# Layer 0 of a two-layer LoRA kernel: another order of loads and products in the first chunk, and another spread of the weight splits over the chunks

## The edit

1. Ahead of everything, TensorE multiplies zeros: VectorE clears `hg_hi`, and TensorE does 8 matmuls of 512 columns with it into a bank that is not read.
2. A is loaded right after the first slice of x and the router's weights, and its 12 matmuls for chunk 0 are interleaved with the router's, slice by slice.
3. W lies as four blocks of output columns in memory; each is loaded, given its identity, split and waited for by itself. The language numbers are loaded from ScalarE's queue.
4. In chunk 0 the logits are turned between the splits of W, and B's lo part is split after the gates.
5. `BEHIND`, the number of weight pieces split in each chunk, goes from (2, 3, 3, 2, 3, 3, 3, 0) to (1, 3, 0, 3, 4, 4, 4, 0).

```diff
-BEHIND = (2, 3, 3, 2, 3, 3, 3, 0)
+BEHIND = (1, 3, 0, 3, 4, 4, 4, 0)
...
                 if k == 0:
                     sp.dma_start(wr_sb[:], wr).then_inc(wr_landed, 16)
-            sp.dma_start(a0_sb[:], a0).then_inc(a0_landed, 16)
-            sp.dma_start(w0_sb[:], w0).then_inc(w0_landed, 16)
-            for j in range(P // SEQ):
-                sp.dma_start(lang_sb[SEQ * j:SEQ * (j + 1), :],
-                             lang[j:j + 1].to_broadcast([SEQ, NCH * SUB])).then_inc(lang_landed, 16)
+                    sp.dma_start(a0_sb[:], a0).then_inc(a0_landed, 16)
+            for m in range(KD):
+                sp.dma_start(w0_sb[:, m], w0[:, m]).then_inc(w0_landed[m], 16)
...
         def _(act):
+            for j in range(P // SEQ):
+                act.dma_start(lang_sb[SEQ * j:SEQ * (j + 1), :],
+                              lang[j:j + 1].to_broadcast([SEQ, NCH * SUB])).then_inc(lang_landed, 16)
...
             for m in range(KD):
                 act.wait_ge(w0_eye, m + 1)
-                cols = slice(m * P, (m + 1) * P)
-                nc.scalar.copy(w0_hi[:, :, cols], w0_sb[:, :, cols]).then_inc(w0_hi_done, 1)
+                nc.scalar.copy(w0_hi[:, m], w0_sb[:, m]).then_inc(w0_hi_done, 1)
+                if m == 0:
+                    load_x(1)
+                if m == 2:
+                    act.wait_ge(x_lo_done, KD)
+                    load_x(2)
...
+            nc.vector.memset(hg_hi[:].bitcast(F32), 0.0).then_inc(warm_zeroed, 1)
...
+            eye(0)
+            w0_low(0)
+            eye(1)
+            turn_logits(0)
+            w0_low(1)
+            eye(2)
+            eye(3)
+            w0_low(2)
+            w0_low(3)
...
+                if c == 0:
+                    dve.wait_ge(w0_hi_done, 3 + KD)
+                    lo(b0_lo[:], b0_sb[:], b0_hi[:], w0_lo_done)
                 for n in pieces_of(c):
                     split_lo(n)
...
             def router(c):
                 for k in range(KD):
                     pe.wait_ge(x_lo_done, KD * c + k + 1)
...
+                    if c == 0:
+
+                        if k == 0:
+                            pe.wait_ge(w0_lo_done, 2)
+                        mm = low_rank(k)
+                if c == 0:
+                    mm.then_inc(h_summed, 1)
+
+
+            pe.wait_ge(warm_zeroed, 1)
+            for _ in range(8):
+                nc.tensor.matmul(aux[:], hg_hi[:, 0:P], hg_hi[:], start=True, stop=True)
             pe.wait_ge(w0_lo_done, 1)
             router(0)
```

More of the change, by code:

```diff
@@ L124, in build @@
         x_hi, x_lo = pair("x", [P, KD, N], only0)
-        w0_hi, w0_lo = pair("w0", [P, KD, D], only0)
+        w0_hi, w0_lo = pair("w0", [P, KD, KD, P], only0)
         a0_hi, a0_lo = pair("a0", [P, KD, P], only0)
@@ L130, in build @@
         first_use = ExitStack()
-        w0_sb = sb("w0_sb", [P, KD, D], where=first_use)
+        w0_sb = sb("w0_sb", [P, KD, KD, P], where=first_use)
         a0_sb = sb("a0_sb", [P, KD, P], where=first_use)
@@ L200, in build @@
         last_ps = [acc[:, 2, 0:DH], rot[:, 2, 0:DH]]
-        wr_landed, a0_landed, w0_landed, b0_landed = sem("wr_landed"), sem("a0_landed"), sem("w0_landed"), sem("b0_landed")
+        wr_landed, a0_landed, b0_landed = sem("wr_landed"), sem("a0_landed"), sem("b0_landed")
+        w0_landed, warm_zeroed = [sem(f"w0_landed{m}") for m in range(KD)], sem("warm_zeroed")
         lang_landed, ids_landed = sem("lang_landed"), sem("ids_landed")
@@ L423, in load_piece @@
                 pool.dma_start(stage[n % NSTAGE][:, 0:width], src).then_inc(stage_landed[n % NSTAGE], 16)
-            pool.wait_ge(w0_landed, 16)
+            pool.wait_ge(w0_landed[KD - 1], 16)
             for n in range(NP):
@@ L485, in _, with load_x @@
         def _(act):
+            def load_x(c):
+                act.dma_start(x_in[c % 2][:], x_v[:, :, c * N:(c + 1) * N]).then_inc(x_landed[c % 2], 16)
+            for j in range(P // SEQ):
+                act.dma_start(lang_sb[SEQ * j:SEQ * (j + 1), :],
+                              lang[j:j + 1].to_broadcast([SEQ, NCH * SUB])).then_inc(lang_landed, 16)
             for k in range(KD):
@@ L492, in _ @@
                     nc.scalar.copy(wr_both[:, :, 0:E0], wr_sb[:]).then_inc(w0_hi_done, 1)
-            act.wait_ge(a0_landed, 16)
-            nc.scalar.copy(a0_hi[:], a0_sb[:]).then_inc(w0_hi_done, 1)
+                    act.wait_ge(a0_landed, 16)
+                    nc.scalar.copy(a0_hi[:], a0_sb[:]).then_inc(w0_hi_done, 1)
             for m in range(KD):
                 act.wait_ge(w0_eye, m + 1)
-                cols = slice(m * P, (m + 1) * P)
-                nc.scalar.copy(w0_hi[:, :, cols], w0_sb[:, :, cols]).then_inc(w0_hi_done, 1)
+                nc.scalar.copy(w0_hi[:, m], w0_sb[:, m]).then_inc(w0_hi_done, 1)
[4 more added lines that the diff above has]
+                    load_x(2)
             act.wait_ge(b0_landed, 16)
             nc.scalar.copy(b0_hi[:], b0_sb[:]).then_inc(w0_hi_done, 1)
[L502 to L507, removed]
             def split_hi(n):
@@ L707, in _ @@
                     lo(wr_both[:, :, E0:2 * E0], wr_sb[:], wr_both[:, :, 0:E0], w0_lo_done)
[L708 to L719, removed]
+                    dve.wait_ge(w0_hi_done, 2)
+                    lo(a0_lo[:], a0_sb[:], a0_hi[:], w0_lo_done)
             dve.wait_ge(lang_landed, 16 * (P // SEQ))
@@ L726, in _, with eye, w0_low, turn_logits @@
             nc.vector.tensor_scalar(bias[:], bias[:], LANG_BIAS, None, ALU.mult).then_inc(gate_step, 1)
-            dve.wait_ge(w0_hi_done, 3 + KD)
-            lo(b0_lo[:], b0_sb[:], b0_hi[:], w0_lo_done)
+            dve.wait_ge(consts_done, 3)
+            def eye(m):
+                dve.wait_ge(w0_landed[m], 16)
+                nc.vector.tensor_tensor(w0_sb[:, m, m], w0_sb[:, m, m], ident[:], ALU.add).then_inc(w0_eye, 1)
+            def w0_low(m):
+                dve.wait_ge(w0_hi_done, 3 + m)
+                lo(w0_lo[:, m], w0_sb[:, m], w0_hi[:, m], w0_lo_done)
+            def turn_logits(c):
+                dve.wait_ge(logitT_summed, c + 1)
+                for q in range(P // SEQ):
+                    nc.vector.transpose(logit_t[SEQ * q:SEQ * q + SEQ],
+                                        rot[0:SEQ, 1, :].rearrange("p (s q t) -> p s q t", s=SUB, q=P // SEQ)[:, :, q]).then_inc(logit_turned, 1)
+            eye(0)
[7 more added lines that the diff above has]
+            w0_low(3)
             def split_lo(n):
@@ L897, in _ @@
                 dve.wait_ge(gate_step, g0)
[L898 to L902, removed]
+                if c > 0:
+                    turn_logits(c)
                 dve.wait_ge(logit_turned, P // SEQ * (c + 1))
@@ L944, in _ @@
                 dve.wait_ge(h_copied, c + 1)
+                if c == 0:
+                    dve.wait_ge(w0_lo_done, 3 + KD)
                 nc.vector.tensor_tensor(hg_sb[:], h_sb[:], rot[:, 2, :], ALU.mult).then_inc(hg_done, 1)
@@ L1128, in _, with low_rank @@
             X = (x_hi, x_lo)
+            def low_rank(k):
+                return product(rot[:, 0, :], both((a0_hi, a0_lo), k), both(X, k), k == 0, k == KD - 1)
             def router(c):
@@ L1134, in router @@
                     pe.wait_ge(x_lo_done, KD * c + k + 1)
-                    nc.tensor.matmul(rot[:, 1, :], wr_both[:, k], x_hi[:, k], start=(k == 0), stop=False)
-                    mm = nc.tensor.matmul(rot[:, 1, :], wr_both[:, k], x_lo[:, k], start=False, stop=(k == KD - 1))
-                mm.then_inc(logitT_summed, 1)
+                    nc.tensor.matmul(rot[:, 1, :], wr_both[:, k], x_hi[:, k], start=(k == 0), stop=False, skip_group_check=True)
+                    mm = nc.tensor.matmul(rot[:, 1, :], wr_both[:, k], x_lo[:, k], start=False, stop=(k == KD - 1), skip_group_check=True)
+                    if k == KD - 1:
+                        mm.then_inc(logitT_summed, 1)
+                    if c == 0:
+                        if k == 0:
+                            pe.wait_ge(w0_lo_done, 2)
+                        mm = low_rank(k)
+                if c == 0:
+                    mm.then_inc(h_summed, 1)
+            pe.wait_ge(warm_zeroed, 1)
+            for _ in range(8):
+                nc.tensor.matmul(aux[:], hg_hi[:, 0:P], hg_hi[:], start=True, stop=True)
             pe.wait_ge(w0_lo_done, 1)
@@ L1141, in _ @@
             for c in range(NCH):
[L1142 to L1146, removed]
+                if c > 0:
+                    for k in range(KD):
+                        mm = low_rank(k)
+                    mm.then_inc(h_summed, 1)
                 for m in range(KD):
@@ L1156, in _ @@
                     for k in range(KD):
-                        mm = product(acc[:, m], both((w0_hi, w0_lo), k, slice(m * P, (m + 1) * P)), both(X, k), k == 0, False)
+                        mm = product(acc[:, m], both((w0_hi, w0_lo), m, k), both(X, k), k == 0, False)
                 mm.then_inc(base_summed, 1)
@@ L1318 @@
```

(2 more changed lines are left out.)

## The computation

```python
# layer 0: dense product, and the two best of 8 experts of rank 16 for each token
logits = x @ Wr.T + 5.0 * one_hot(language_of_the_sequence)
topw, topi = top_k(logits, 2)
gates = sum(one_hot(topi) * softmax(topw)[..., None])
h = einsum('btd,erd->bter', x, A)
x = x + x @ W.T + 2.0 * einsum('bter,bte,eor->bto', h, gates, B)

# layer 1: gated MLP (512 -> 1376 -> 512), each product with one of 16 adapters of rank 16,
# chosen by the sequence
x = x + lora_down(silu(lora_gate(x)) * lora_up(x))
```

## Where the time went without the edit

| | |
|---|---|
| median of 3 runs | 977.54 us (976.25 to 979.32) |
| the profiled execution's own time | 978.54 us |
| its span in the profile | 977.0 us |
| TensorE busy | 961.6 us, 98% of the span |
| VectorE busy | 660.4 us, 68% |
| ScalarE busy | 208.8 us, 21% |
| granted TensorE clock, mean | 0.997 |
| TensorE's share of the chain that ended last | 94% |
| TensorE busy from 0 to 15.4 us | 9.39 us, 20 matmuls |
| granted clock from 67 to 86 us | 0.92 |

### Profiler output for the unedited kernel

How to read it: one execution, slowest core, us unless ns; L and a number is a source line. 1 busy time by engine, 2 the same in 40 slices (tenths; PEclk the granted TensorE clock), 3 DMA queues, 4 the chain that set the end, 5 groups by cost and what they waited for, 6 DMA issues and landing times.

```text
span 977.0 us, 19223 instructions
## 1 busy us (share of the span) xinstructions
PE 961.6 (98%) x5350; PEld 863.1 (88%) x5350; DVE 660.4 (68%) x2071; ACT 208.8 (21%) x349; POOL 234.0 (24%) x449
## 2 busy tenths in 40 slices
PE   7999999999999999999999999999999999999997
PEld 5878888799999999999999999999999999999997
DVE  6786664877666666666666666666666666676662
ACT  4444343321111111111111111111111111111110
POOL 2000100232222222222222222222222222223112
PEclk9999999999999999999999999999999999999999
DMA  7768857656565666666666565656666565556543
GB/s 278 251 202 220 214 196 242 197 180 186 177 175 180 185 182 183 183 183 183 173 183 182 174 179 178 177 174 181 179 177 177 173 172 174 178 171 184 174 131 89
DMA packets 94836, 180.15 MB, mean 184 GB/s; under 512 B 22675, under 2 KB 56212, under 8 KB 93396
## 3 DMA queue, kind: packets, MB, share of 16 engines
q1 hardware_dynamic: 48768, 84.42, 29.3%
q10 hardware_dynamic: 29092, 53.05, 17.7%
q0 software_dynamic: 16944, 42.30, 15.1%
HBM read 125.03 MB, written 54.66 MB: 184 GB/s over the span
## 4 chain that ended last, share of the span: by engine, by line
PE 94%; DVE 3%; DMA 1%; issue 0%; ACT 0%; SPq 0%; DVEq 0%; ACTq 0%
PE acc L1203 26%; PE rot L1121 9%; PE rot L1122 9%; PE rot L1123 9%; PE acc L1121 7%; PE acc L1122 7%; PE acc L1123 7%; PE aux L1121 4%; PE aux L1122 4%; PE aux L1123 4%; PE rot L1187 2%; PE aux L1187 1%; PE acc L1187 1%; DMA a_sb<-a 1%; PE rot L1135 1%; PE rot L1136 1%
## 5 line engine op out<-in xcount | busy, mean ns | idle before, releaser
L1203 PE MATMUL acc<-wd,z_hi 128*128 128x272 f32 x1364 | 226.7, 288 | 0.0
L1203 PEld LDWEIGHTS acc<-wd,z_hi 128*128 128x128 f32 x1364 | 195.4, 189 | 0.7
L1121 PE MATMUL rot<-wg,xs_hi 128*128 128x480 f32 (+3 forms) x384 | 144.1, 375 | 0.3 <-ACT s_sb L591 0.3
L1122 PE MATMUL rot<-wg,xs_hi 128*128 128x480 f32 (+3 forms) x384 | 144.0, 375 | 0.0
L1123 PE MATMUL rot<-wg,xs_lo 128*128 128x480 f32 (+3 forms) x384 | 143.5, 374 | 0.0
L1203 PE MATMUL acc<-wd,z_lo 128*128 128x272 f32 x682 | 140.8, 288 | 0.0
L979 DVE STREAM_TRANSPOSE t_blocks<-t_rep 32x64 f32<-32x64 f32 x512 | 120.9, 236 | 7.7
L1203 PEld LDWEIGHTS acc<-wd,z_lo 128*128 128x128 f32 x682 | 106.2, 188 | 0.0
L443 POOL DMA_DIRECT2D xt_in<-x_scratch x128 | 69.2, 541 | 151.4 <-issue 151.4
L475 POOL DMA_DIRECT2D out<-res x124 | 62.4, 503 | 177.2 <-DVE res L1039 159.7
L990 DVE STREAM_TRANSPOSE t_blocks<-td_rep 32x32 f32<-32x32 f32 x480 | 97.4, 203 | 7.2
(11 more groups left out here) (233 smaller groups left out, 1604.4 us busy)
## 6 DMA issues: line engine op xcount, KB each, us to landing
act_scratch<-y ACTq DMA_DIRECT2D x31, 704.0 KB, 4.3
z<-act_scratch ACTq DMA_DIRECT2D x124, 176.0 KB, 3.7
b_sb<-b_scratch SPq DMA_DIRECT2D x128, 128.0 KB, 2.6
b_sb<-b_scratch SPq DMA_DIRECT2D x128, 120.0 KB, 2.5
b_sb<-b_scratch SPq DMA_DIRECT2D x128, 96.0 KB, 2.5
x_scratch<-y_out SPq DMA_DIRECT2D x8, 1024.0 KB, 7.5
xt_in<-x_scratch POOLq DMA_DIRECT2D x128, 64.0 KB, 2.5
xt_scratch<-yx POOLq DMA_DIRECT2D x32, 256.0 KB, 2.3
```

The costliest lines, as they stand in the source:

```text
L1121: nc.tensor.matmul(out, wh, xh, start=first, stop=False, skip_group_check=True)
L1122: nc.tensor.matmul(out, wh, xl, start=False, stop=False, skip_group_check=True)
L1203: mm = nc.tensor.matmul(down_ps[h], part[:, f], wd[:, w, h * DH:(h + 1) * DH], start=(f == 0 and part is z_hi and w == 0), stop=False, ski ...
```

## Timing with the edit

About level: a run takes 0.17% less time than it did.

The changed kernel took 974.99 us (median of 11 runs, 974.18 to 977.65), the kernel before 976.53 us in the same comparison (11 runs, 975.83 to 979.32). The ratio is 0.9983, 95% interval 0.9975 to 0.9991: 1.5 us faster by the medians, a third of what was forecast. The forecast was also counted from 977.54 us, the median of three runs, which was 1.0 us above the 976.53 us of the 11.

The account below looks back on a forecast made before the run. TensorE was taken to bound the kernel, losing time in layer 0's chunks 2 and 0. The terms 3.6 - 0.2 + 1.6 = 5.0 us, taken from 977.5, gave 972.5 us, 8 times in 10 between 970.0 and 975.2.

Parts of the forecast that it names:

- The whole 3.6 us of chunk 2 should come back: Chunk 2 of layer 0: with no pieces split there, B no longer waits for hg_lo, regaining about 3.6 us.
- The pieces go where VectorE waits for TensorE; up to 0.3 us: Chunk 3: VectorE's 3.16 us wait is just about filled by planning and three pieces; up to 0.3 us of waiting expected.
- Chunk 0, "1.6 us": Chunk 0: earlier A, earlier high clock and earlier W, less the work ahead of hg, gain 1.6 us.
- near 13: Chunk 0: W hangs on its first block's identity, cast and subtraction after x_lo, so it starts near 13 us.
- B's lo and one piece ahead of hg would cost some: Chunk 0: these splits stand ahead of hg, one reason the gates move by less than W; no separate size given.
- The zeros cost nothing: Start of chunk 0: the matmuls of zeros cost nothing, as TensorE has no other work then.
- The rest should only shift: Rest of the kernel: it follows TensorE and should only shift; no gain or loss counted.
- The strongest rival: Chunks 3 to 6: B waits about 1 us, half speed follows, 2 us lost each, about 980.5 us; slower by over 0.3%: 0.04.

## Looking back

### Why the prediction was wrong

The forecast was 972.5 us, a gain of 5.0 us; measured were 974.99 us against 976.53 us in the same comparison. The direction was right, the size was not. The gain was missed by 3.5 us. The time was missed by only 2.5, by luck: the starting point, 977.5 us from three runs, was 1.0 us above that of the later comparison. Terms used below: a chunk is 512 tokens of layer 0, a piece is a part of layer 1's weights that VectorE splits during layer 0, B is the last product of a chunk, and it waits for `hg_lo`, which VectorE makes after the pieces of the chunk. The fair pair of traces is the kernel after (span 972.6 us) and a second, typical trace of the kernel before (span 974.6 us). They are 2.0 us apart, and the distances between the gate transposes share that out:

| from gates to gates | before, second trace | after | difference |
|---|---|---|---|
| start to chunk 0 | 22.68 | 20.24 | -2.44 |
| chunk 0 to 1 | 19.01 | 19.37 | +0.36 |
| chunk 1 to 3 | 39.65 | 37.53 | -2.12 |
| chunk 3 to 4 | 18.79 | 19.08 | +0.29 |
| chunk 4 to 5 | 18.78 | 20.23 | +1.45 |
| chunk 5 to 7 | 37.58 | 37.75 | +0.17 |
| chunk 7 to the end | 818.1 | 818.4 | +0.3 |

**The main cause of the small gain: chunk 2 was worth 2.1 us and not 3.6, and chunks 3 to 6 gave back 1.9 us and not 0.2.** Chunk 0 gained 2.1 us in this pair, and 0.3 us were lost behind chunk 7 and 0.3 outside the span. The sum is 2.1 - 1.9 + 2.1 - 0.3 - 0.3 = 1.7 us, the difference of the two executions' own times (976.15 and 974.43 us). Of the 1.9 us, most was lost in chunk 4. There B waited 1.20 us for `hg_lo`, because VectorE stood idle for 3.46 us ahead of the split of the chunk's fourth piece, whose 512 KB load took 17.6 us. With the plan's small stores moved out of chunk 3 that load took 7.7 us, the wait was gone, and layer 0 reached its last gates 1.34 us earlier (152.86 instead of 154.20 us). The kernel's own time stayed at 974.83 us, since the plan then came late for layer 1; what the wait in chunk 4 is worth is thus shown in the trace of layer 0 and not in a time. Four small stores added in chunk 1 made the same slow stretch there: 25, 42 and 66 GB/s where 182, 230 and 357 had been.

**"The whole 3.6 us of chunk 2 should come back": mis-sized.** The mechanism was right, the wait of 1.83 us for `hg_lo` is gone. But 1.5 us of the 3.6 (41.16 against 39.65 us from the gates of chunk 1 to those of chunk 3) were the lower clock behind the wait in the one execution that had been traced. In a second trace of the same kernel the wait is 1.83 us again and the clock stays high, and the change gains 2.12 us there. Of 60 later executions of the kernel before, 16 had a mean granted clock of 0.997 or less, so the median holds the wait and not the fall. The profiled execution's own time, 978.54 us against a median of 977.54 of three runs, was the hint: a loss read from one execution was subtracted from a median.

**"The pieces go where VectorE waits for TensorE; up to 0.3 us": the step that failed.** VectorE's idle time ahead of hg (3.16 us in chunk 3 before the change) was taken as the only price of another piece. In chunk 3 that was near the mark: it lost 0.29 us, and as much (0.28) with the plan's stores moved out of it. In chunk 4 the piece had to be loaded first. There are four stage buffers, and the load of each piece waits for the split of the piece four before it. So the last three pieces of chunk 4 are loaded only after splits in chunk 3, and chunk 3 is where the plan's four stores, of 0.1 to 0.5 KB each, are under way. The trace of before showed both: loads of pieces took up to 13.8 us there, and from 80 to 83 us the DMA engines had a share of 0.98 at 29 GB/s. With three pieces in chunk 4, B had no wait there. How much such a load costs depends on when TensorE arrives: B of chunk 4 waited 0.84, 1.20 and 1.26 us in three traces with the new chunk 0, and with the new spread on the old chunk 0 it waited 0.26 us there and 0.40 us in chunk 5, and chunks 3 to 5 lost 1.5 us in all.

**Chunk 0, "1.6 us": not shown to be wrong.** In the fair pair it gained 2.44 us by its gates and lost 0.36 us behind them, 2.1 in all. But chunk 0 differs from execution to execution: the gates of chunk 1 were turned at 40.67, 41.69 and 42.64 us in the three traces with the old order (the first of them with one piece in chunk 0, the others with two), and at 39.61 to 40.02 us in the four with the new order and one piece in chunk 0. The gain is thus 0.7 to 3.0 us by the pair that one takes. W started at 11.78 us rather than near 13, and at 12.12 and 12.19 us in two other traces with the same chunk 0. TensorE waited there for the split of W's first block as forecast, 0.3 to 0.9 us in three traces, though hardly at all in the changed kernel's own. That B's lo and one piece ahead of hg would cost some was right: B waited 0.33 us. What was not said is how much hangs on the one piece: with two pieces there and the old spread everywhere else, the new order of chunk 0 took 977.7 us against 976.76, nothing gained, since B waited 1.91 us and lost the clock after it in the trace.

**"The zeros cost nothing": no cost was seen, and no gain either.** Without the matmuls of zeros the kernel took 975.41 us, no resolvable difference, and the gates of chunk 1 came 0.13 us later in the trace.

**"The rest should only shift": nearly.** From the gates of chunk 7 to the end the span was 0.3 us longer. And the time outside the span grew: an execution's time minus its span is 1.47 to 1.59 us in all executions of the kernel before and with the new spread alone, and at least 1.78 us in all executions with the new chunk 0, with the zeros or without (medians 1.81 to 1.85). So about 0.3 us come with the rearranged start, for a reason that no run here isolates.

**The strongest rival** (each of chunks 3 to 6 waits 1 us and loses the clock, 980.5 us) had the right place and the wrong size: one chunk had such a wait, of 1.20 us, and the clock stayed at 1.00 in the trace. The two slowest of 11 runs (977.37 and 977.65 us) may be executions in which it fell; none of them was traced.

Two rules of the Trainium skill bear on this. One kernel's matmuls went from 0.43 to 0.23 us apart at 13.1 us in one trace and at 15.4 us in another. The page "TensorE: Matmul & The Clock Gate" of the Trainium skill, in the section "What's actually happening", says that the point at which a starting kernel reaches the high clock varies, by 0.5 us either way, as the hardware's window runs free of the kernel's start. The traces agree that it varies; here it did by more, 2.3 us. The same kernel also lost the high clock after the same wait in one trace and not in the other; whether for the same reason no run shows. Four stores of 0.5 KB took the median load of a 512 KB piece beside them from 5.9 to 11.3 us. The page "DMA: Bandwidth & Descriptors" of the Trainium skill, in the section "Specifications", says that transfers under 512 B fall below line rate, as the DMA engine reads, modifies and writes. Whether the loads were slowed by this rule the runs don't show.

### What to carry to other kernels

Before a loss is read from a trace and subtracted from a median, compare the traced execution's own time and mean clock with the median's: 1.5 us of a 3.6 us loss here were missing from a second execution of the same kernel. Slack of the engine that would take over work is not yet room for it; ask when the work's data is loaded, which buffer its load waits for, and what else is on the DMA queues then. And a short wait ahead of matmuls costs itself in every execution; with the waits of 1.8 to 1.9 us here it cost about as much again in those in which the clock fell after it.

### What the runs showed of the hardware

- Stores of 4 bytes per partition (0.5 KB, 128 packets) held up the large transfers issued with them: four of them took 3 us stretches from 182, 230 and 357 GB/s down to 25, 42 and 66. In chunk 3, with the plan's four stores of 0.1 to 0.5 KB, the DMA engines showed a share of 0.68 to 1.25 at 26 to 60 GB/s for 9 us. Those four took 6.6 to 11.6 us to land.
- A wait of 1.83 to 1.91 us cost either itself or 1.5 to 1.8 us more: 1.51 us by the distance of the gate transposes in one trace (41.16 against 39.65 us), and in another, of the kernel with the new chunk 0 and the old spread, 1.49 us in chunk 2 (41.14 against 39.65) and at most 1.78 us in chunk 0 (22.46 us from gates to gates, of which 18.77 and the wait of 1.91 are accounted for). The clock fell at once in the first (B's first matmul at 66.58 us) and 1.5 us after B had begun in chunk 0 of the second (25.54 and 27.03 us). Each time the matmuls then ran 0.43 us apart for 3.0 to 3.5 us. A wait of 1.20 us left the clock high in its trace.
- The profile's granted clock read 1.00 from 9 to 12 us of the kernel before, while its matmuls started about 0.43 us apart. The same distance went with a granted clock of 0.50 (1.2 GHz) from 27.0 to 30.4 us of the kernel with the new chunk 0 and the old spread. Slowness at the start is seen in the matmuls' distance and not in that column.
